# A graph kernel's sorting stage: other order of its lots, and the gate's h part made in the out-row stage

## The chip, the cores and the metric

The kernel runs on one core of a Trainium2 chip. The metric is the time of one execution in microseconds of device time, as the median of several runs. Beside it stands one profiled execution, whose instructions can be read from a trace. The engines are called PE (TensorE; PEld is its weight load), DVE (VectorE), ACT (ScalarE), POOL (GpSimd) and SP (SyncE, which here only issues DMAs).

## The reference

3125 nodes with 256 features and 100,000 edges go through four layers, each of the form `x = layernorm(x + layer(x))`. The change touches the first layer only:

```
h        = (x - mean) * rsqrt(var + eps) * gamma + beta      # statistics over the nodes
a_in     = segment_sum((h @ W_in  + b_in )[src] * iw, dst)
a_out    = segment_sum((h @ W_out + b_out)[dst] * ow, src)
xi       = concat(a_in, a_out) @ W_x2i + b_x2i
hh       = h @ W_h2h                                         # the gate's h part
i_i, i_n = split(xi);  h_i, h_n = split(hh)
gate, new = sigmoid(i_i + h_i), tanh(i_n + h_n)
h        = new + gate * (h - new)
```

The other three are a relational layer (8 edge types), an attention layer in hyperbolic space and a second relational layer. They gather rows by `src` or `dst` and sum them, too, and the change leaves them as they are.

## The kernel before

The nodes lie in T = 25 tiles of 128. The program is a row of stages, each a block of its own: the engines run their own instruction lists, wait on semaphores, and meet at the block's end, when all DMAs of the stage have landed. There is no planner; the order on each engine is the order in which the Python code emits the instructions. The first two stages matter here.

`sort_edges` (L163) brings the edges into the order of their target tile. First each edge's rank is computed (L334 to L526). Then come the lots. A lot is 14 columns of 128 edges; two lots make a group, and there are NG = 28 groups, so 56 lots. For a lot, DVE makes one-hot rows and multiplies them with the records (`give_values`: L534, L537, L541, all in one of two buffers u = n % 2), ACT makes the other half of the one-hot rows (`far`, L729 and L733), and PE multiplies 14 pairs of them (`lot`, L651), both lots of a group summing into one PSUM tile. ACT copies the sum to one of four staged slots (`take_group`, L740), and POOL writes it to the device memory with eight indirect DMAs (L807), which need the slot's earlier eight to have landed:

```
for n in range(NG):
    far(2 * n)
    if n: take_group(n - 1)
    far(2 * n + 1)
```

PE and DVE run `lot(2n)`, `lot(2n + 1)` or their values, and then, between two groups, pieces of other work: in group 0 the sums over x for the mean (L679), in groups 1 to 5 the sums of squares (L685), in groups 6 to 10 the normalization of h (L1282, a helper's line), at group 10 the product of the gate's weights (L696 to L701, copied at L592 and L594), and from group 11 on two tiles a group of the gate's h part: PE turns a tile of h over (`turn_over`, L660), DVE copies it (`turned_back`, L549), PE multiplies it with W_h2h and adds the biases (`from_h`, L668 and L670), DVE copies the product (`take_gates`, L556), and SP stores it in `gates_from_h` (L325). Two PSUM buffers and two SBUF buffers serve the tiles in turn.

`spread_rows` (L820), the out-row stage, starts with loads of the sorted records (L878). For each of 212 groups of four columns DVE makes one-hot rows (`build`, L919), PE turns them over (L1012), ACT copies them (L898), PE gathers the rows of h by a product with them (`gather`, L1022) into one of three PSUM slots `p_r`, DVE scales them into one of six slots of `rows` (`make`, L927 and L929), and POOL writes the four columns' rows out with four indirect DMAs (L1061). `make` waits until the slot's earlier rows have landed; `gather` n waits for `make` n - 3.

The h part is read much later, by `gated_update` (L1379), from the device memory.

Of the kernel before, what the change touches and what calls it, by code (L numbers as in the profile page):

```python
# [24 lines left out]
P = 128  # L25
N = 3125
E = 100000
D = 256
# [4 lines left out]
T = -(-N // P)  # L33
# [11 lines left out]
NG = EC // GC  # L45
# [117 lines left out]
def sort_edges(nc, g, a, rec_dram, h_dram, rows_dram, gate_dram):  # L163
# [5 lines left out]
    with ExitStack() as ctx:  # L169
# [87 lines left out]
        w_h = g.big[:, T * D + 12 * D:T * D + 16 * D].rearrange("p (s i) -> p s i", s=2)  # L257
# [5 lines left out]
        bias_row = later[0:3, 11 * D:11 * D + P]  # L263
        mean, rstd, var, tmp = (later[:, (11 + n) * D:(12 + n) * D] for n in range(4))
        h_turned = later[:, 5 * D:7 * D].rearrange("p (b s n) -> p b s n", b=2, s=2)
        h_made = later[:, 7 * D:11 * D].rearrange("p (b i) -> p b i", b=2)
        free, gate_in, product, copied, h_turn, h_back, h_product, h_copied = (m.sem(n) for n in (
            "free", "gate_in", "product", "copied", "h_turn", "h_back", "h_product", "h_copied"))
        gate_out = [m.sem(f"gate_out_{b}") for b in range(2)]
# [6 lines left out]
        SQUARED_AT, SCALED_AT, WEIGHTS_AT, GATES_AT = 5, 6, 10, 11  # L276
# [4 lines left out]

        def gate_tiles(n):
            return range(min(2 * (n - GATES_AT), T), min(2 * (n - GATES_AT) + 2, T)) if n >= GATES_AT else ()

        @block.sync
        def _(sp):
# [25 lines left out]
            sp.dma_start(w_h, a["L0_gnn_W_h2h"].rearrange("(s p) i -> p s i", p=P)).then_inc(gate_in, 16)  # L312
# [8 lines left out]
            sp.dma_start(gate_dram[0].ap().rearrange("(s p) i -> p s i", p=P), w_made).then_inc(gate_out[1], 16)  # L321
            sp.dma_start(gate_dram[1].ap(), b_made).then_inc(gate_out[1], 16)
            for t in range(T):
                sp.wait_ge(h_copied, t + 1)
                sp.dma_start(gate_dram[2].ap()[t * P:(t + 1) * P, :], h_made[:, t % 2, :]).then_inc(gate_out[t % 2], 16)  # L325
# [3 lines left out]
            sp.wait_ge(gate_out[0], 16 * (T // 2 + 1))  # L329
            sp.wait_ge(gate_out[1], 16 * (T // 2 + 2))  # L330
# [3 lines left out]
        def _(dve):  # L334
# [210 lines left out]
            def turned_back(t):  # L545
                dve.wait_ge(h_turn, t + 1)
                if t >= 2:
                    dve.wait_ge(h_product, t - 1)
                nc.vector.tensor_copy(h_turned[:, t % 2, :, :], total[:, t % 2, 0:2 * P].rearrange(  # L549
                    "p (s n) -> p s n", s=2)).then_inc(h_back, 1)  # L550

            def take_gates(t):
                dve.wait_ge(h_product, t + 1)
                if t >= 2:
                    dve.wait_ge(gate_out[t % 2], 16 * (t // 2) + (32 if t % 2 else 0))
                nc.vector.tensor_copy(h_made[:, t % 2, :], ranks[:, t % 2, 0, :]).then_inc(h_copied, 1)  # L556

            dve.wait_ge(weights_in, 2)
            dve.wait_ge(indexed, 1)
            for n in range(NG):  # L560
                give_values(2 * n)
                give_values(2 * n + 1)
# [25 lines left out]
                if n == WEIGHTS_AT:  # L588
                    v.did(nc.vector.tensor_copy(bias_row, g.ident[0:3, 2:3].broadcast_to([3, P])))
# [12 lines left out]
        def _(pe):  # L602
# [53 lines left out]
            def turn_over(t):  # L656
                if t >= 2:
                    pe.wait_ge(h_back, t - 1)
                for s in range(2):
                    last = nc.tensor.transpose(total[:, t % 2, s * P:(s + 1) * P], g.h[:, t, s * P:(s + 1) * P], g.ident[:])  # L660
                last.then_inc(h_turn, 1)

            def from_h(t):
                pe.wait_ge(h_back, t + 1)
                if t >= 2:
                    pe.wait_ge(h_copied, t - 1)
                for s in range(2):
                    nc.tensor.matmul(ranks[:, t % 2, 0, :], h_turned[:, t % 2, s, :], w_h[:, s, :],  # L668
                                     start=s == 0, stop=False)
                nc.tensor.matmul(ranks[:, t % 2, 0, :], bias_row, b_made, start=False, stop=True).then_inc(h_product, 1)  # L670

            for n in range(NG):
                lot(2 * n)
                lot(2 * n + 1)
# [14 lines left out]
                elif n == WEIGHTS_AT:  # L689
                    pe.wait_ge(gate_in, 16 * 9)  # L690
# [11 lines left out]
                elif n == GATES_AT:  # L702
                    pe.wait_ge(copied, 5)
                    pe.wait_ge(h_ready, 5)
                for t in gate_tiles(n):
                    turn_over(t)
                    if t:
                        from_h(t - 1)
            from_h(T - 1)

        @block.scalar
        def _(act):
# [29 lines left out]
            for n in range(NG):  # L742
# [2173 lines left out]
```

## Time and profile before

| what | value |
|---|---|
| runs of the kernel (us) | 7172.4, 7176.3, 7179.1; median 7176.3 |
| the profiled execution | 7186.5 us; span of its trace 7184.8 us |
| PE, PEld busy | 4749.4 us (66%), 3122.8 us (43%) |
| DVE busy | 3843.3 us (53%) |
| ACT busy | 1644.8 us (23%) |
| POOL busy | 4877.3 us (68%) |
| first lot's product (L651) | starts at 166.2 us |
| out-row stage's loads (L878) | start at 610.1 us |
| its first and last row DMA (L1061) | start at 636.6 and 1716.0 us |
| next stage's first gather (L1127) | starts at 1725.1 us |

A profile is one execution with all its instructions, times in us from the span's start. "Busy" is the time in which an engine works on an instruction; DMA-issuing instructions of SP don't count, the indirect DMAs of POOL do, since POOL makes their descriptors. "Issue" is time in front of an instruction in which its engine waited for nothing that the profile shows. An arrow `<-` names what ended an idle time. No engine is busy throughout, so what a stage costs is read from the stage itself.

### The profile page before, as it was taken

What the parts mean: (1) busy time and instruction counts of PE and PEld (TensorE: products, weight loads), DVE (VectorE), ACT (ScalarE), POOL (GpSimd) and SP (SyncE); (2) the same over time, 40 slices, a digit from 0 to 9 for tenths busy, and PEclk for the clock granted to TensorE, in tenths of its full rate; (3) what the DMA queues carried; (4) which work ended last, traced back from release to release, by engine and by line L of the source; (5) the groups of instructions that cost most, each with busy time, mean ns of one, the idle gap of its engine ahead of it and who ended that gap; (6) DMA issues with size and microseconds to landing.
All of it is one profiled execution on the core that took longest, in us unless ns stands there. A gap on an engine that the chain in (4) does not pass through costs nothing. (4 is left out here: it accounts for less than half of the span.)

```text
span 7184.8 us, 69881 instructions
## 1 busy us (share of the span) xinstructions
PE 4749.4 (66%) x18720; PEld 3122.8 (43%) x18720; DVE 3843.3 (53%) x9478; ACT 1644.8 (23%) x5358; POOL 4877.3 (68%) x5168
## 2 busy tenths in 40 slices
PE   4776656665777776855555547777768869555564
PEld 2654444443555554433433323333326654333343
DVE  7745444444767775633333255555558883444545
ACT  1432111112334331200000032222218872000000
POOL 3756777777777774077777627777759971777775
PEclk8887787787999998977777669999989989777776
DMA  4111222224667666433333647777778973333333
GB/s 113 46 33 61 105 105 106 105 105 151 212 210 211 212 212 111 165 105 105 105 105 105 94 80 222 220 219 220 220 173 285 299 249 145 108 105 105 105 105 94
DMA packets 410752, 1048.09 MB, mean 146 GB/s; under 512 B 139699, under 2 KB 173015, under 8 KB 403838
## 3 DMA queue, kind: packets, MB, share of 16 engines
q0 software_dynamic: 208768, 559.57, 28.1%
q1 hardware_dynamic: 201598, 484.06, 20.8%
q8 instruction: 159, 2.61, 0.2%
q14 instruction: 227, 1.86, 0.1%
HBM read 724.14 MB, written 319.14 MB: 145 GB/s over the span
## 5 line engine op out<-in xcount | busy, mean ns | idle before, releaser
L1225 POOL DMA_INDIRECT rel_rows<-relation_rows,g_rec x1656 | 1576.1, 952 | 823.8 <-issue 485.0
L1237 PE MATMUL rel_sums<-rel_rows,rel_hot 128*128 128x256 f32 x3312 | 1220.8, 533 | 909.6 <-DMA rel_rows<-relation_rows,g_rec 909.5
L1237 PEld LDWEIGHTS rel_sums<-rel_rows,rel_hot 128*128 128x128 f32 x3312 | 834.4, 264 | 1296.1 <-DMA rel_rows<-relation_rows,g_rec 1143.7
L1264 DVE TENSOR_TENSOR g_acc<-rel_sums,g_acc 128x256 f32 x1232 | 522.8, 424 | 1260.8 <-PE rel_sums L1237 853.6
L2223 POOL DMA_INDIRECT nmax_rows<-messages,g_rec x848 | 804.2, 948 | 394.4 <-issue 256.7
L1061 POOL DMA_INDIRECT rows_by_src<-spread_rows,g_rec x848 | 822.1, 969 | 284.6 <-issue 258.3
L1127 POOL DMA_INDIRECT both_rows<-batch_normed,g_rec x848 | 806.4, 951 | 263.7 <-issue 260.8
L2271 DVE TENSOR_TENSOR g_big<-nmax_short,g_big 128x512 f32 x848 | 586.7, 692 | 493.3 <-PE nmax_short L2244 444.2
L2244 PE MATMUL nmax_short<-nmax_rows,g_ident_b 128*128 128x512 bf16 x2544 | 716.2, 392 | 0.0
L1149 PE MATMUL both_sums<-both_rows,both_hot 128*128 128x257 f32 x1696 | 440.2, 404 | 287.6 <-issue 271.6
L1022 PE MATMUL spread_p_r<-g_big,spread_hot_t 128*128 x1696 | 584.8, 505 | 29.6 <-issue 27.4
L2381 POOL TENSOR_SCALAR att_hot<-g_iota,g_rec 128x128 f32<-128x128 f32 x636 | 488.3, 787 | 58.6 <-PEq L2431 44.4
L2241 PE MATMUL nmax_short<-nmax_away,nmax_minus_ident 128*128 128x512 bf16 x848 | 332.4, 392 | 294.0 <-issue 215.7
L1149 PEld LDWEIGHTS both_sums<-both_rows,both_hot 128*128 128x128 f32 x1696 | 317.2, 197 | 408.2 <-issue 346.7
L1177 DVE TENSOR_TENSOR g_big<-both_out_sums,g_big 128x257 f32 x808 | 343.7, 425 | 252.3 <-DVE g_big L1177 96.8
L1022 PEld LDWEIGHTS spread_p_r<-g_big,spread_hot_t 128*128 128x128 f32 x1696 | 414.0, 256 | 107.6 <-issue 35.6
L807 POOL DMA_INDIRECT records_by_dst<-sort_staged,sort_block_i x224 | 280.2, 1251 | 219.5 <-ACT sort_staged L740 155.4
L2404 ACT ACTIVATE att_weighted<-g_big,att_weighted 128x64 f32<-128x64 f32 x1696 | 425.0, 333 | 9.9 <-DMA g_big<-kept_rows 9.5
L1140 PE MATMUL both_out_sums<-both_out_rows,both_out_hot 128*128 128x257 f32 x1616 | 389.1, 384 | 54.5 <-ACT both_out_hot L1114 54.0
L2244 PEld LDWEIGHTS nmax_short<-nmax_rows,g_ident_b 128*128 128x128 bf16 x2544 | 254.6, 100 | 299.2 <-issue 37.9
L1247 DVE TENSOR_SCALAR rel_hot<-g_iota,g_rec 128x128 f32<-128x128 f32 x1656 | 372.1, 296 | 10.2 <-PEq L114 10.2
L927 DVE COPY spread_rows<-g_rec 128x12 f32<-128x12 f32 x212 | 38.6, 182 | 595.2 <-DMA rows_by_src<-spread_rows,g_rec 595.1
(505 smaller groups left out, 6474.7 us busy)
## 6 DMA issues: line engine op xcount, KB each, us to landing
kept_rows<-nmax_rows SPq DMA_DIRECT2D x212, 536.0 KB, 3.2
g_big<-kept_rows SPq DMA_DIRECT2D x212, 536.0 KB, 5.1
both_out_rows<-rows_by_src SPq DMA_DIRECT2D x202, 520.0 KB, 3.7
second_local_row<-local_of_edge SPq DMA_DIRECT2D x53, 512.0 KB, 7.0
rel_rows<-relation_rows,g_rec POOLq DMA_INDIRECT x1656, 2.8
relation_rows<-mix_table SPq DMA_DIRECT2D x25, 1024.0 KB, 3.9
relation_rows<-fin_table SPq DMA_DIRECT2D x25, 1024.0 KB, 3.8
rows_by_src<-spread_rows,g_rec POOLq DMA_INDIRECT x848, 2.4
```

Of the source, the lines that this page charges most:

```text
L1022: last = nc.tensor.matmul(p_r[:, r % 3, q, :], hot_t[:, r % 4, q, :], h_tiles[:, bass.ds(tiles[unit % 16], 1), :].rearrange("p t d -> p (t ...
L1061: pool.indirect_dma_start(rows_dram.ap(), bass.IndirectOffsetOnAxis(ap=g.numbers[0][:, n * GRP + q, 7:8], axis=0), rows[:, slot(r).start + ...
L1127: pool.indirect_dma_start(rows[:, slot(n).start + q, 0:D], None, h_dram.ap(), bass.IndirectOffsetOnAxis(ap=g.numbers[0][:, n * GRP + q, 0: ...
L1149: last = nc.tensor.matmul(sums[:, unit % 4, 0:width], hot[:, j, :], rows[:, j, :], start=of == 0, stop=of == GRAIN[0] - 1)
L1225: pool.indirect_dma_start(rows[:, slot(n).start + q, 0:words], None, table, bass.IndirectOffsetOnAxis(ap=g.numbers[k][:, n * GRP + q, word ...
L1237: last = nc.tensor.matmul(sums[:, unit % slots, 0:width], hot[:, j, :], rows[:, j, :], start=of == 0, stop=of == GRAIN[k] - 1)
L1264: nc.vector.tensor_tensor(at, sums[:, unit % slots, 0:width], at, ALU.add).then_inc(added, 1)
L2223: pool.indirect_dma_start(rows[:, n % RING * GRP + q, :], None, msg_dram.ap(), bass.IndirectOffsetOnAxis(ap=g.numbers[0][:, n * GRP + q, 0 ...
L2244: last = nc.tensor.matmul(short[:, q, :, :], g.ident_b[:], halves[:, j, :, part].unsqueeze(2).broadcast_to([P, H, P]), start=False, stop=p ...
L2271: nc.vector.tensor_tensor(at, short[:, c % GRP, :, :], at, ALU.max).then_inc(taken, 1)
L2381: last = nc.gpsimd.tensor_scalar(hot[:, n % RING, q - 1, :], g.iota[:], g.rec[0][:, n * GRP + q, 2:3], None, ALU.is_equal)
L2404: last_one = nc.scalar.activation(weighted[:, to, h * DH:(h + 1) * DH], head_rows[:, at, h, 0:DH], ACT.Copy, scale=weighted[:, to, D + h:D ...
```

## The change

In the sort the h part goes: `turned_back`, `take_gates`, `turn_over`, `from_h`, their semaphores and the 25 stores. DVE and ACT now prepare two lots ahead, one lot at a time, and the work between groups stands behind the first lot of its group instead of the second. In the out-row stage the rows use two of the three PSUM slots, and the third holds the h part of one tile at a time: its transposes, their copy, the products and their copy are emitted in groups 0, 2, 4 and 6 of the tile's eight, from group 4 on. The weights of h and the made biases are loaded at that stage's start, and the stores follow there.

```diff
 (sort_edges, DVE)
-            for n in range(NG):
-                give_values(2 * n)
-                give_values(2 * n + 1)
+            give_values(0)
+            give_values(1)
+
+            def between(n):
                 if n == 0:
                     dve.wait_ge(summed, 1)
...
-                for t in gate_tiles(n):
-                    turned_back(t)
-                    if t:
-                        take_gates(t - 1)
-            take_gates(T - 1)
+
+            for n in range(2 * NG):
+                if n + 2 < 2 * NG:
+                    give_values(n + 2)
+                if n % 2 == 0:
+                    between(n // 2)
 (sort_edges, PE)
-            for n in range(NG):
-                lot(2 * n)
-                lot(2 * n + 1)
+            def between(n):
                 if n == 0:
                     pe.wait_ge(x_in, 64)
...
-                for t in gate_tiles(n):
-                    turn_over(t)
-                    if t:
-                        from_h(t - 1)
-            from_h(T - 1)
+
+            for n in range(2 * NG):
+                lot(n)
+                if n % 2 == 0:
+                    between(n // 2)
 (sort_edges, ACT)
-            for n in range(NG):
-                far(2 * n)
-                if n:
-                    take_group(n - 1)
-                far(2 * n + 1)
-                if n == SCALED_AT:
+            far(0)
+            far(1)
+            for n in range(2 * NG):
+                if n % 2:
+                    take_group(n // 2)
+                if n + 2 < 2 * NG:
+                    far(n + 2)
+                if n == 2 * SCALED_AT:
                     roots.root(act, rstd[:], var[:])
-            take_group(NG - 1)
 (spread_rows)
+        p_turned = p_r[:, 2, 0, :].rearrange("p (s n) -> p s n", s=2)
+        p_made = p_r[:, 2, 2:4, :].rearrange("p q d -> p (q d)")
+        FIRST_AT, EACH = 4, 8
+        def step_of(n, at):
+            t, rest = divmod(n - FIRST_AT, EACH)
+            return t if 0 <= t < T and rest == at else None
 (spread_rows, SP, behind the loads of the records)
+            sp.dma_start(w_h[:], a["L0_gnn_W_h2h"].rearrange("(s p) i -> p s i", p=P)).then_inc(w_in, 16)
+            sp.dma_start(b_made[:], gate_dram[1].ap()).then_inc(w_in, 16)
+            for t in range(T):
+                sp.wait_ge(h_copied, t + 1)
+                sp.dma_start(gate_dram[2].ap()[t * P:(t + 1) * P, :], h_made[:]).then_inc(gate_out, 16)
+            sp.wait_ge(gate_out, 16 * T)
 (spread_rows, DVE, behind make(i, r))
-                nc.vector.tensor_tensor(rows[:, slot(r), 0:D], p_r[:, r % 3, :, :],
+                nc.vector.tensor_tensor(rows[:, slot(r), 0:D], p_r[:, n % 2, :, :],
...
+                    t = step_of(i * STURN + r, 2)
+                    if t is not None:
+                        dve.wait_ge(h_turn, t + 1)
+                        if t:
+                            dve.wait_ge(h_product, t)
+                        nc.vector.tensor_copy(h_turned[:], p_turned).then_inc(h_back, 1)
+                    t = step_of(i * STURN + r, 6)
+                    if t is not None:
+                        dve.wait_ge(h_product, t + 1)
+                        if t:
+                            dve.wait_ge(gate_out, 16 * t)
+                        nc.vector.tensor_copy(h_made[:], p_made).then_inc(h_copied, 1)
...
+            nc.vector.tensor_copy(bias_row[:], g.ident[0:3, 2:3].broadcast_to([3, P]))
...
-            dve.sem_inc(row_made, 3)
+            dve.sem_inc(row_made, 2)
 (spread_rows, PE, behind gather(i, r), which now writes p_r[:, n % 2, q, :])
+                    t = step_of(i * STURN + r, 0)
+                    if t is not None:
+                        if t:
+                            pe.wait_ge(h_back, t)
+                        for s in range(2):
+                            last = nc.tensor.transpose(p_turned[:, s, :], h_tiles[:, t, s * P:(s + 1) * P], g.ident[:])
+                        last.then_inc(h_turn, 1)
+                    t = step_of(i * STURN + r, 4)
+                    if t is not None:
+                        pe.wait_ge(w_in, 32)
+                        pe.wait_ge(h_back, t + 1)
+                        if t:
+                            pe.wait_ge(h_copied, t)
+                        for s in range(2):
+                            nc.tensor.matmul(p_made, h_turned[:, s, :], w_h[:, s, :], start=s == 0, stop=False)
+                        nc.tensor.matmul(p_made, bias_row[:], b_made[:], start=False, stop=True).then_inc(h_product, 1)
 (spread_rows, POOL)
-                    pool.wait_ge(row_made, n + 4)
+                    pool.wait_ge(row_made, n + 3)
```

## Rows read from the trace of the kernel before

**Rows 1.** The page's costliest groups; each with busy time, mean ns, idle time before.
```profile
L1061 POOL DMA_INDIRECT rows_by_src<-spread_rows,g_rec x848 | 822.1, 969 | 284.6 <-issue 258.3
...
L807 POOL DMA_INDIRECT records_by_dst<-sort_staged,sort_block_i x224 | 280.2, 1251 | 219.5 <-ACT sort_staged L740 155.4
```

**Rows 2.** The source view of line 807: durations in ns, then its waits.
```profile
L807 POOL DMA_INDIRECT records_by_dst<-sort_staged,sort_block_i x224: 955/962/7843, 176.0 to 605.5; - x112
...
  issue: 64.1, 210
```

**Rows 3.** Stretches (us): PE, PEld, DVE, ACT, POOL busy (instructions), clock, DMA, GB/s.
```profile
202.30:294.00 91.70, 75.01 (x552) 71.03 (x551) 89.04 (x80) 58.44 (x154) 74.94 (x56) 0.91 0.11 29
294.00:322.10 28.10, 23.55 (x95) 13.29 (x93) 11.23 (x14) 9.62 (x26) 22.92 (x18) 0.88 0.49 159
322.10:546.20 224.10, 172.99 (x856) 126.27 (x856) 108.01 (x119) 76.05 (x204) 129.57 (x106) 0.86 0.10 31
...
636.60:1717.00 1080.40, 640.03 (x2517) 462.21 (x2515) 455.75 (x1301) 122.53 (x209) 822.07 (x848) 0.78 0.29 105
```

**Rows 4.** Who waited for whom, 322 to 546 us: total, times, longest.
```profile
POOL records_by_dst L807 <- ACT sort_staged L740: 65.1, 10, 7.3
...
PE sort_ranks L651 <- DVE g_acc L541: 51.0, 12, 4.3
```

**Rows 5.** POOL's timeline in the sort: start, duration, and idle time before.
```profile
176.04 1.22 POOL L807 DMA_INDIRECT records_by_dst<-sort_staged,sort_block_i  x1 [69.37 <-ACT sort_staged L740]
...
202.28 1.06 POOL L807 DMA_INDIRECT records_by_dst<-sort_staged,sort_block_i  x1 [16.16 <-ACT sort_staged L740]
...
605.46 0.96 POOL L807 DMA_INDIRECT records_by_dst<-sort_staged,sort_block_i  x1 [0.30 <-issue]
```

**Rows 6.** PE's timeline at the sort's first lots.
```profile
166.25 8.60 PE L651 MATMUL sort_ranks<-g_acc,g_rec 128*128 128x128 f32 x56 [8.55 <-DVE g_acc L541]
174.69 10.96 PE L679 MATMUL sort_p_mean<-g_x,g_ones_f 128*128 128x256 f32 x50
```

**Rows 7.** Timelines of POOL and of DVE at one pair of lots.
```profile
342.29 1.03 POOL L807 DMA_INDIRECT records_by_dst<-sort_staged,sort_block_i  x1 [0.30 <-issue]
343.62 2.64 POOL L807 DMA_INDIRECT records_by_dst<-sort_staged,sort_block_i  x1 [0.30 <-issue]
...
350.04 0.96 POOL L807 DMA_INDIRECT records_by_dst<-sort_staged,sort_block_i  x1 [0.30 <-issue]
...
343.41 2.02 DVE L541 TENSOR_TENSOR g_acc<-g_rec,g_acc 128x1792 f32<-128x1792 f32 x1
...
346.88 2.02 DVE L541 TENSOR_TENSOR g_acc<-g_rec,g_acc 128x1792 f32<-128x1792 f32 x1
```

**Rows 8.** The same timelines at the pair behind the weight products.
```profile
306.24 7.84 POOL L807 DMA_INDIRECT records_by_dst<-sort_staged,sort_block_i  x1 [0.30 <-issue]
...
311.24 2.00 DVE L541 TENSOR_TENSOR g_acc<-g_rec,g_acc 128x1792 f32<-128x1792 f32 x1
```

**Rows 9.** Groups of instructions by line, to 2000 us: the h part.
```profile
L668 PE MATMUL sort_ranks<-g_big,sort_hots 128*128 128x512 f32 x100 | 47.2, 594 | 0.3 <-DVE sort_hots L549 0.3
...
L670 PE MATMUL sort_ranks<-sort_hots 3*128 3x512 f32 x50 | 28.0, 640 | 0.0
...
L556 DVE COPY sort_hots<-sort_ranks 128x512 f32<-128x512 f32 x25 | 17.3, 692 | 60.5 <-PE sort_ranks L670 60.5
...
L549 DVE COPY sort_hots<-sort_total 128x256 f32<-128x256 f32 x25 | 10.4, 420 | 70.0 <-PE sort_total L660 70.0
...
L660 PE MATMUL sort_total<-g_ident,g_big 128*128 128x128 f32 x50 | 10.0, 285 | 0.0
```

**Rows 10.** Timelines of POOL and of DVE at a copy out of PSUM.
```profile
489.38 0.96 POOL L807 DMA_INDIRECT records_by_dst<-sort_staged,sort_block_i  x1 [0.30 <-issue]
...
489.29 0.69 DVE L556 COPY sort_hots<-sort_ranks 128x512 f32<-128x512 f32 x1 [2.35 <-PE sort_ranks L670]
```

**Rows 11.** Groups of instructions by line, 637 to 1717 us: the out-row stage.
```profile
L927 DVE COPY spread_rows<-g_rec 128x12 f32<-128x12 f32 x211 | 38.4, 182 | 595.2 <-DMA rows_by_src<-spread_rows,g_rec 595.1
```

More of the change, by code:

```diff
@@ L262, in sort_edges @@
         unit = later[0:1, 5 * D - 4:5 * D - 1]
-        bias_row = later[0:3, 11 * D:11 * D + P]
         mean, rstd, var, tmp = (later[:, (11 + n) * D:(12 + n) * D] for n in range(4))
[L265 to L269, printed above, removed]
+        free, gate_in, product, copied, gate_out = (m.sem(n) for n in (
+            "free", "gate_in", "product", "copied", "gate_out"))
         block = ctx.enter_context(nc.Block())
@@ L274, in sort_edges @@
         rest = E - full * EC
-        SQUARED_AT, SCALED_AT, WEIGHTS_AT, GATES_AT = 5, 6, 10, 11
+        SQUARED_AT, SCALED_AT, WEIGHTS_AT = 5, 6, 10
         PIECE = T // 5
@@ L280, in group_sum @@
             return ranks[:, n % 2, 1, 0:P]
-        def gate_tiles(n):
-            return range(min(2 * (n - GATES_AT), T), min(2 * (n - GATES_AT) + 2, T)) if n >= GATES_AT else ()
         @block.sync
@@ L320, in _ @@
             sp.wait_ge(copied, 5)
[L321 to L325, printed above, removed]
+            sp.dma_start(gate_dram[0].ap().rearrange("(s p) i -> p s i", p=P), w_made).then_inc(gate_out, 16)
+            sp.dma_start(gate_dram[1].ap(), b_made).then_inc(gate_out, 16)
             for r in range(STAGES):
@@ L588, in _ @@
                 if n == WEIGHTS_AT:
-                    v.did(nc.vector.tensor_copy(bias_row, g.ident[0:3, 2:3].broadcast_to([3, P])))
                     for s in range(4):
@@ L654, in lot @@
                 last.then_inc(lot_done, 1)
[L656 to L670, printed above, removed]
-            for n in range(NG):
-                lot(2 * n)
-                lot(2 * n + 1)
+            def between(n):
                 if n == 0:
@@ L689, in _ @@
                 elif n == WEIGHTS_AT:
-                    pe.wait_ge(gate_in, 16 * 9)
+                    pe.wait_ge(gate_in, 16 * 8)
                     for k in range(2):
@@ L840, in spread_rows @@
         raw = g.big[:, (T + 2) * D:(T + 2) * D + TILES * 2 * P * WORDS].rearrange("p (k j w) -> p k j w", k=TILES, w=WORDS)
+        w_h = m.sb("w_h", [P, 2, 2 * D])
+        h_turned = m.sb("h_turned", [P, 2, P])
+        h_made = m.sb("h_made", [P, 2 * D])
+        b_made = m.sb("b_made", [3, 2 * D])
+        bias_row = m.sb("bias_row", [3, P])
+        p_turned = p_r[:, 2, 0, :].rearrange("p (s n) -> p s n", s=2)
+        p_made = p_r[:, 2, 2:4, :].rearrange("p q d -> p (q d)")
+        w_in, h_turn, h_back, h_product, h_copied, gate_out = (m.sem(n) for n in (
+            "w_in", "h_turn", "h_back", "h_product", "h_copied", "gate_out"))
+        FIRST_AT, EACH = 4, 8
         raw_in = [m.sem(f"raw_in_{k}") for k in range(TILES)]
@@ L1017, in gather @@
                 pe.wait_ge(row_made, i * STURN + (r + 1))
+                n = i * STURN + r
                 for q in range(GRP):
@@ L1021, in gather @@
                         tiles[:] = tiles_of(nc, mybir.EngineType.PE, g, 0, unit)
-                    last = nc.tensor.matmul(p_r[:, r % 3, q, :], hot_t[:, r % 4, q, :],
+                    last = nc.tensor.matmul(p_r[:, n % 2, q, :], hot_t[:, r % 4, q, :],
                                             h_tiles[:, bass.ds(tiles[unit % 16], 1), :].rearrange("p t d -> p (t d)"),
@@ L2878, in build @@
         sort_edges(nc, g, a, rec_dram, h_dram, rows_dram, gate_dram)
-        spread_rows(nc, g, rec_dram, rows_dram)
+        spread_rows(nc, g, a, rec_dram, rows_dram, gate_dram)
         both_sums(nc, g, h_dram, rows_dram)
```

21 lines of the change are left out of this document (2 added, 19 removed).

## The prediction, made before the changed kernel was run

> **What bounds the kernel now.** I read the page's costliest groups first: the two groups of indirect DMAs that GpSimd (POOL) issues in the stages touched, L807 in the sort and L1061 in the spread [rows 1]. The reader is to see that between L1061's instructions stands only "issue", 258.3 us over 847 gaps, 0.305 each, with a single wait of 26.3 us ahead of the first: the spread runs at POOL's pace of 0.969 + 0.305 = 1.274 us an instruction, and 848 of them are its 1080 us. L807 is different: of its 219.5 us idle, 155.4 are waits for ScalarE's (ACT's) copy of a finished group. Then the busy times by stretch [rows 3]: in the spread DVE is busy 456 and PE 640 of 1080 us, so both have room; from 322 to 546 us, where the gate's h part is made between the lots, POOL is busy 130 and PE 173 of 224 us, and nothing is full. There POOL waits 65.1 us for groups [rows 4]. The ends are in the timeline [rows 5]: POOL's first sort DMA starts at 176.04 after an idle 69.37 us, the second group's only at 202.28, the last one ends at 606.4. The spread can't begin before all have landed: the sort ends when POOL has issued 224 DMAs, and from 176.0 to 606.4 this queue spent 280.2 busy, 64.1 in issue and 155.4 - 69.4 = 86.0 waiting for groups (sum 430.3, all of it).
>
> An instruction left alone takes 0.962 (the median) and 0.305 of issue (64.1 / 210), 1.265 us together [rows 2], so 224 would be busy 215.5 us; the other 64.7 us of L807 are slowdowns beside DVE. Where DVE works with hardly a gap, busy 89.0 of the 91.7 us from 202 to 294, POOL never stops (74.9 busy and 56 times 0.305) and issues only 56 instructions, 1.638 us each, 0.373 too many [rows 3]. Where DVE makes a pair of lots and stops, four instructions from 342.29 to 350.04 take 7.75 us for 5.06, 2.7 too many; the one that starts inside the long multiply L541 (343.41 to 345.43) ends 0.83 us after it [rows 7]. Over the gate stretch as a whole it is (129.6 - 106 x 0.962) / 12 = 2.3 a pair [rows 3], at 12 pairs [rows 4].
>
> **The change, part by part: the sort.** What goes are, for each of 25 tiles, two transposes, a product with the weights in four instructions, the bias in two, and two copies out of PSUM: 10.0 + 47.2 + 28.0 = 85.2 us of PE and 10.4 + 17.3 = 27.7 us of DVE [rows 9], each step waiting for the other engine. Two tiles stand between two groups of lots, and that is why POOL runs dry. Without them a group of lots costs DVE 2 x 3.47 = 6.95 us (from one lot's L541 at 343.41 to the next one's at 346.88) [rows 7], and PE 8.60 us at its slower [rows 6]; with two buffers, values (3.47) and products (4.3) of a lot in turn give (3.47 + 4.3) / 2 x 2 = 7.8 a group. POOL needs at least 8 x 1.265 = 10.1. So what is late next is POOL itself; four staged slots keep up to three groups, 30 us, ready for it. Even now the weight products did not stop it: from 294 to 322 us POOL was busy 22.9 us, and 18 gaps of 0.305 fill the 28.1 [rows 3]. The sum:
> - Waits of POOL for groups: 86.0 to 0.
> - First group later. Now PE makes lots 0 and 1 (8.60) and then the 50 sums over x (10.96) [rows 6]. After the change the sums stand behind lot 0: 166.25 + 4.3 + 10.96 + 4.3 = 185.8, and as now 1.2 until POOL starts (174.85 to 176.04): 187.0, which is 11.0 later. DVE waits for the same sums, but has made lot 2 by then. PE does lot 2 to 190, ten sums of squares (10.96 / 5 = 2.2) and lot 3 to some 196.5; POOL, busy with group 0 until 197 at the least, does not stop. +11.0.
> - Issue: of 224 starts 210 were gaps of issue [rows 2]; the other 13 after the first become such gaps, +4.0.
> - Slowdown beside DVE: the lots now all meet a busy POOL. DVE starts without gaps and gets ahead until the ring is full, near group 10, at about 300 us: (300 - 187) / 1.638 = 69 instructions with 0.373 more, 26. Then lots 22 to 55, 17 pairs, at 2.4 (between the gate stretch's 2.3 and the 2.7 of the rows): 41. Then once the long one of 7.84 us after the weights [rows 8], whose 6.9 are 4.5 over a pair's 2.4. Together 71.5 for 64.7 now, +6.8.
>
> Sum: -86.0 + 11.0 + 4.0 + 6.8 = -64.2. POOL ends at 187.0 + 215.5 + 68.1 + 71.5 = 542.1 for 606.4. From below the slowdown is 0.945 a lot in the second part (two instructions a lot of 3.475 us, where they would take 2.53: the gapless pace), 32 for 41 and no long one: gain 78. From above, 1.5 a lot when lots come singly (an instruction that starts in L541 ends 0.83 after its 2.02 us: it loses 2.02 + 0.83 - 0.96 = 1.9, less what had gone by), 51 for 34 of them, and four long ones for one, +13.5: gain 41.
>
> In "Who interferes with whom" the page "SBUF — State Buffer" of the Trainium skill says that a GpSimd instruction that reads SBUF is shut out by a DVE instruction with two SBUF inputs, but holds from a probe that such a tensor_tensor did not stall the DMAs that POOL issues. By the second the slowdown after the change would be nothing and the time 71.5 lower still; the trace's 2.64 us beside L541, for 0.96 alone, speaks against it [rows 7], and the measurement decides.
>
> **The spread.** Added are the same 85.2 us of PE and 27.7 of DVE, a tile in eight groups, plus a load of the h weights (512 KB) and of three bias rows, one copy of a bias row (shorter than the 0.42 us of L549 [rows 9], in DVE's idle start) and 25 stores of 256 KB from SP. None is on POOL's queue. PE would have 725 and DVE 484 of 1080 us. Each new wait sits two groups behind what releases it, so PE and DVE rarely stop there; behind such a wait stand the next group's transposes, gathers or rows. The cover is the ring of six: DVE waits 595 us for rows to land before it may make more [rows 11], so it leads POOL by five groups, 25 us, and a whole tile's chain is 3.4 us of PE and 1.1 of DVE. The lost third PSUM slot: gather n now waits for the rows of n-2, for 212 groups PE's whole work is 3.0 us each (640 / 212) and DVE's 2.15 (456 / 212) [rows 3], so a slot's round is at most 5.2 and with two slots 2.6 a group, against POOL's 4 x 1.274 = 5.1. If the cover were gone all 113 us would be paid, since POOL has no slack there. Two things could reach POOL directly: the copies out of PSUM might slow its DMAs as the lots do, and the loads might hold the first groups. For the first, the instruction at 489.38 beside such a copy took 0.96 [rows 10]: 0, at most 27.7. For the second, the weights are queued behind the four loads of the records and needed only at group 8: 0; if they shared the way, at most 512 KB of the 1.7 MB that the start's 26.3 us load, 8. Nothing is gained here either, since POOL's 848 instructions stay. The SP stores moved out of the sort ended before POOL did; they were not on its path.
>
> The profiled execution took 7186.5 us (span 7184.8 and 1.7 around it), 10.2 above the median of 7176.3 of the runs; the difference is carried over to the median: 7176.3 - 64.2 = 7112.
>
> **The rivals.**
> - A, the forecast: POOL bounds the sort to its end. 7098 to 7135 by the bounds above, 7112. Chance 0.76.
> - B, the gain is partly paid back in the spread (copies slow POOL, or the two slots make it wait): 10 to 28 us of the 64, 7122 to 7140. For it: POOL has no slack there. Against: [rows 10, 11]. 0.08.
> - C, the change doesn't do what it says: the gap of POOL was not the gate but the chain DVE, PE, ACT with its two buffers, and it stays, as 60 of the 86 us; with the 11 later start the time is 7176.3 - 26 + 11 + 4 + 6.8 = 7172. For it: in the gate stretch PE waits 51.0 us for values, in 12 stops [rows 4]. Against: from 202 to 294 us, without the gate, POOL never waited after its first group [rows 3]. 0.05.
> - D, slower: a DMA instruction that starts with the first step of a burst of lots is held to the burst's end. At 306.24 one was, 7.84 us, to 0.84 after the second L541 (313.24) [rows 8]. If every pair did that, 6.9 x 26.5 = 183 for 71.5: POOL ends at 187.0 + 215.5 + 68.1 + 183 = 653.6, the time is 7223. It decides from (606.4 - 187.0 - 215.5 - 68.1) / 26.5 = 5.1 us a pair. For it: after the change POOL is always busy when a burst begins. Against: of the twelve bursts of the gate stretch none did it, or its 106 instructions would not sum to 129.6 us [rows 3], and that one came as SP, behind the same copies, stored 1 MB of weights. 0.06.
> - E, less slowdown than 26 + 32: lots fall so that few meet an instruction's start. With none at all POOL ends at 187.0 + 215.5 + 68.1 = 470.6 and the time is 7040: 7040 to 7098. Against: [rows 3, 7]. 0.05. The probe on the Trainium skill's page "SBUF — State Buffer" ("Who interferes with whom") would be this case's far end.
>
> **How the numbers follow.** Time 7112. The range 7090 to 7140 holds A, B and the near end of E, about 0.85; C, D and most of E lie outside. A measurement of this kernel can tell 0.2%, 14 us, from no change. Faster by more than that: A, B and E, 0.76 + 0.08 + 0.05 = 0.89. Same: C, 0.05. Slower: D, 0.06.
>
> **What would show it.** Right: the waits of L807 for ACT after its first start near 0; POOL's first sort DMA near 187, its last near 542; 224 instructions at 1.55 to 1.6 us; the spread from its first to its last row DMA still 1080 us, with only "issue" between. Wrong: a wait for ACT that comes back every group (C), instructions of 5 us and more in each pair (D), L1061's mean above 0.98 or waits for rows in the middle of the spread (B).

## The result: 74.7 us faster

| | before | after |
|---|---|---|
| median of four runs, us | 7177.7 (7172.4 to 7181.2) | 7103.0 (7101.8 to 7106.4) |
| profiled execution, us (span) | 7186.5 (7184.8) | 7101.8 (7100.1) |
| POOL's first sort DMA, end of its last | 176.0, 606.4 | 186.3, 531.1 |
| first and last row DMA of the spread | 636.6, 1716.0 | 560.8, 1637.9 |
| first gather of the stage behind it | 1725.1 | 1647.0 |

The ratio is 0.9897 (95%: 0.988 to 0.9914). The time lies inside the range, 9 us under the forecast of 7112, and comes from the sort, as forecast. L762 is now the sort's DMA on POOL, L1067 the spread's, L521, L524 and L528 the three DVE instructions of a lot, L626 the lots on PE, L694 ACT's copy of a finished group.

The page's costliest groups of the kernel after, for [rows 1]; busy us, mean ns, then idle time before:

```profile
L1067 POOL DMA_INDIRECT rows_by_src<-spread_rows,g_rec x848 | 820.0, 967 | 283.9 <-issue 258.1
...
L762 POOL DMA_INDIRECT records_by_dst<-sort_staged,sort_block_i x224 | 276.9, 1236 | 148.0 <-ACT sort_staged L694 80.0
```

The spread's line has not moved (822.1 to 820.0 busy, 258.3 to 258.1 issue). The sort's has lost idle time, 219.5 to 148.0, and hardly any busy time, 280.2 to 276.9. The source view of the sort's line, after, for [rows 2], says which idle time went:

```profile
L762 POOL DMA_INDIRECT records_by_dst<-sort_staged,sort_block_i x224: 954/1214/2629, 186.3 to 530.2; - x112
its engine sat idle before it (us, times) until:
  ACT sort_staged L694: 80.0, 1
  issue: 68.0, 223
who waited for it (us, times):
  ACT sort_staged L694: 79.3, 13
```

There is a single wait for a group, the one ahead of the first DMA. It is now ACT that waits, 13 times, for POOL to free a staged slot: the sort has become POOL's from its first DMA to its last.

Busy times by stretch, after, for [rows 3]: length, then PE, PEld, DVE, ACT, POOL (instructions), granted clock, DMA share, GB/s:

```profile
202.30:294.00 91.70, 68.96 (x462) 61.42 (x463) 86.48 (x77) 52.23 (x138) 74.64 (x57) 0.86 0.13 34
294.00:322.10 28.10, 27.23 (x181) 20.56 (x180) 19.10 (x18) 15.58 (x43) 22.31 (x20) 0.96 0.39 124
322.10:500.00 177.90, 116.61 (x817) 113.34 (x815) 99.16 (x85) 88.57 (x240) 142.84 (x116) 0.81 0.03 6
560.80:1638.80 1078.00, 683.09 (x2717) 491.01 (x2715) 479.18 (x1351) 122.56 (x209) 819.93 (x848) 0.82 0.31 111
```

The first row is as before (57 instructions in 91.7 us, 56 then). From 322 us, where POOL issued 106 instructions in 224 us, it issues 116 in 178. The timelines of PE and POOL, after, show the start and the end, for [rows 5, 6]:

```profile
165.74 5.43 PE L626 MATMUL sort_ranks<-g_acc,g_rec 128*128 128x128 f32 x28 [8.54 <-DVE g_acc L528]
171.00 10.96 PE L636 MATMUL sort_p_mean<-g_x,g_ones_f 128*128 128x256 f32 x50
181.80 6.41 PE L626 MATMUL sort_ranks<-g_acc,g_rec 128*128 128x128 f32 x56
```
```profile
186.28 1.82 POOL L762 DMA_INDIRECT records_by_dst<-sort_staged,sort_block_i  x1 [80.00 <-ACT sort_staged L694]
...
530.18 0.96 POOL L762 DMA_INDIRECT records_by_dst<-sort_staged,sort_block_i  x1 [0.30 <-issue]
```

The sums over x stand between lot 0 and lot 1, and the first group waits for them.

### The profile page after: what moved, and what is told of

The parts are those of the page before. It is cut to its first block and busy times, and to the rows that moved or that the text cites. A ratio compares the mean times of both kernels' runs of the same rounds, so it can differ in the third digit from the quotient of the medians.

```text
span 7100.1 us, 69883 instructions
## 1 busy us (share of the span) xinstructions
PE 4692.3 (66%) x18720; PEld 3107.5 (44%) x18720; DVE 3837.9 (54%) x9478; ACT 1643.1 (23%) x5358; POOL 4860.1 (68%) x5168
## 5 line engine op out<-in xcount | busy, mean ns | idle before, releaser
L1067 POOL DMA_INDIRECT rows_by_src<-spread_rows,g_rec x848 | 820.0, 967 | 283.9 <-issue 258.1
L1012 PE MATMUL spread_p_r<-g_big,spread_hot_t 128*128 x1696 | 548.3, 480 | 358.9 <-DVE spread_rows L905 268.4
L1012 PEld LDWEIGHTS spread_p_r<-g_big,spread_hot_t 128*128 128x128 f32 x1696 | 383.7, 237 | 450.8 <-issue 388.5
L762 POOL DMA_INDIRECT records_by_dst<-sort_staged,sort_block_i x224 | 276.9, 1236 | 148.0 <-ACT sort_staged L694 80.0
L1253 DVE TENSOR_SCALAR rel_hot<-g_iota,g_rec 128x128 f32<-128x128 f32 x1656 | 370.7, 295 | 10.2 <-PEq L114 10.2
L1146 PEld LDWEIGHTS both_out_sums<-both_out_rows,both_out_hot 128*128 128x128 f32 x1616 | 308.2, 191 | 96.7 <-issue 49.9
```

The lines of the kernel that those rows point to most:

```text
L1012: last = nc.tensor.matmul(p_r[:, n % 2, q, :], hot_t[:, r % 4, q, :], h_tiles[:, bass.ds(tiles[unit % 16], 1), :].rearrange("p t d -> p (t ...
L1067: pool.indirect_dma_start(rows_dram.ap(), bass.IndirectOffsetOnAxis(ap=g.numbers[0][:, n * GRP + q, 7:8], axis=0), rows[:, slot(r).start + ...
L1146: last = nc.tensor.matmul(out_sums[:, unit % 4, 0:width], out_hot[:, j, :], out_rows[:, j, 0:width], start=of == 0, stop=of == GRAIN[1] - 1)
```

## The experiments

Seven runs and the repeat of the change came from another chip, on which the kernel before took 7190.6 and 7191.2 (two sets), 13 to 14 more than on the first; the ratios are to those. The last four are one run each beside one of before, 7177.6.

**The two halves.** The change does two things: the sort's work goes lot by lot instead of in pairs, and the gate's h part leaves the sort. The order alone, e1_order_only, on the kernel before:

```
-            for n in range(NG):
-                give_values(2 * n)
-                give_values(2 * n + 1)
...
+            for n in range(2 * NG):
+                if n + 2 < 2 * NG:
+                    give_values(n + 2)
+                if n % 2 == 0:
+                    between(n // 2)
```

> Only the order of the lots is changed; the gate's h part stays between them in the sort. Theory (the sort ends when POOL has issued its 224 DMAs; the gain is its waits for groups, caused by the h part's chain between PE and DVE): the wait ahead of the second group goes (16 us), the first group comes 10 us later, and since values are made ahead of the chain, the gate stretch's group shrinks from 18.7 us to some 15, so about half of its 65 us of waits stay: 7125 to 7160 us, about 7140. Rival (the order of the lots is what pays): all waits go, 7110 us or less, as after the whole change. Second rival (the order only matters together with the move): 7170 to 7185.

Measured: 7163.1, ratio 0.9954 (0.9937 to 0.997), 27.4 us faster. Waits and busy times from 322 to 546 us in e1_order_only, for [rows 3, 4]:

```profile
POOL records_by_dst L818 <- ACT sort_staged L750: 48.6, 11, 6.3
```
```profile
322.10:546.20 224.10, 211.63 (x1077) 146.74 (x1077) 131.95 (x139) 97.43 (x264) 144.54 (x113) 0.84 0.10 32
```

Lots in single file shorten the waits (65.1 to 48.6) but do not end them: PE is now busy 211.6 of 224.1 us where it was busy 173.0, with the h part's products between the lots. The gate's work itself, not only its place in the order, kept POOL from its groups.

The move alone, e2_move_only, on the kernel after:

```
-            for n in range(2 * NG):
-                lot(n)
-                if n % 2 == 0:
-                    between(n // 2)
+            for n in range(NG):
+                lot(2 * n)
+                lot(2 * n + 1)
+                between(n)
```

> Only the h part is moved to the out-row stage; the lots keep the old order. Theory: POOL starts at 176, waits 16 us ahead of the second group as before the change, then never again, and with 62 us of slowdown ends near 538: 6 to 8 us after the whole change, so about 7110 us. Rival (order pays at least half): 7135 us or more. Also open: whether the one DMA instruction of 7.84 us behind the weight products comes again; if the start of a burst of lots causes it, it comes again with this order, if a coincidence with the store's traffic of that one execution, it need not.

Measured: 7128.7, ratio 0.9914 (0.9898 to 0.9931), 61.9 us faster. POOL's first sort DMA starts at 176.1 as before the change, two waits of 16.4 us together are left behind it (16.1 for the second group, the sums over x again), and one instruction of 7.86 us comes back. POOL ends at 541.4.

The whole change once more on that chip, without an edit:

> The changed kernel itself, for comparison on the same chip. Expected ratio to the kernel before: 0.9897 as measured first, within 0.0015.

Measured: 7114.7, ratio 0.9893 (0.9878 to 0.9908), 76.5 us faster; POOL starts at 187.8 and ends at 533.9. So most of the gain is the move's. The order adds 7.5 us to it in the sort, within the 6 to 8 expected: it removes the 16.4 of waits and 3.3 of busy time (281.5 to 278.2), and gives 11.6 back by the later first group and 0.6 in issue. The medians of the two kernels differ by 14.0, their profiled executions by 8.5; no profile shows where the rest of the 14.0 lies.

**The spread's cover.** e3_one_slot leaves the rows one PSUM slot instead of two, so that a gather waits for the rows just before it:

```
-                nc.vector.tensor_tensor(rows[:, slot(r), 0:D], p_r[:, n % 2, :, :],
+                nc.vector.tensor_tensor(rows[:, slot(r), 0:D], p_r[:, 0, :, :],
...
-            dve.sem_inc(row_made, 2)
+            dve.sem_inc(row_made, 1)
```

> The whole change, but the rows use one PSUM slot instead of two in the out-row stage. Theory (POOL's 5.1 us a group bound that stage with room): a round of one slot is some 2.6 us of gather, 1.4 of rows and the hand-overs, about 4.5, still under 5.1: the stage stays at 1077 us within 5, the time within 5 of the change's 7103. By the prediction's own upper bound for a round (5.2) it would be up to 20 us longer. Rival (the PSUM slots are the hidden bound): the stage grows by 100 us or more.

Measured: 7119.0, ratio 0.9901 (0.9881 to 0.9921); the change itself has 0.9893. The source view of the spread's DMA in e3_one_slot:

```profile
L1067 POOL DMA_INDIRECT rows_by_src<-spread_rows,g_rec x848: 956/960/1452, 563.0 to 1637.8; - x170
its engine sat idle before it (us, times) until:
  issue: 254.7, 836
  DVE spread_rows L905: 29.8, 12
who waited for it (us, times):
  DVE spread_rows L903: 450.7, 190
```

From first to last row DMA it takes 1074.8 us, where the kernel after took 1077.1. DVE's wait for rows to land shrinks from 566.1 to 450.7 us: the slots' cost is there and is paid out of that wait. The ring of six covers it, with 450 us to spare.

**The slowdown.** e4_psum_operands gives DVE's large instructions of a lot one operand in PSUM: the column one-hots, which L528 multiplies with the records, and the iota row that L521 and L524 compare with.

```
-        column_hot = early[:, 2 * LOT * P:2 * LOT * (P + B32)].rearrange("p (u q c) -> p u q c", u=2, q=LOT)
+        column_hot = total[:, :, 0:LOT * B32].rearrange("p u (q c) -> p u q c", q=LOT)
...
+            iota_p = ranks[:, 0, 0, 0:P]
+            c.step(nc.vector.tensor_copy(iota_p, g.iota[:, 0:P]))
...
-                    column_hot[:, u, :, :], g.iota[:, 0:B32].unsqueeze(1).broadcast_to([P, LOT, B32]),
+                    column_hot[:, u, :, :], iota_p[:, 0:B32].unsqueeze(1).broadcast_to([P, LOT, B32]),
```

> The whole change, but in the lots each of DVE's three instructions reads at most one operand from SBUF: the iota that is compared and the one-hot columns lie in PSUM (the weight products use two other PSUM banks for it). The arithmetic is the same. Theory (POOL's DMA instructions are held up by DVE instructions with two SBUF operands): the 61 us by which L762 is above 224 times 0.962 shrink to 5 to 10 (the normalization of h keeps two SBUF operands), POOL's last sort DMA ends near 475 to 480, the time is 7045 to 7055 us. Rival (the slowdown comes from the DMA traffic or the descriptor rings, whatever DVE does): still 531 and 7103. Second rival (reading PSUM makes DVE so slow that DVE bounds the lots): longer than 7103.

Measured: 7072.1, ratio 0.9835 (0.9818 to 0.9851), 118.5 us faster than before and 42.6 faster than the change on that chip. Groups of POOL and of DVE from 294 to 490 us in e4_psum_operands:

```profile
L767 POOL DMA_INDIRECT records_by_dst<-sort_staged,sort_block_i x149 | 142.7, 958 | 52.6 <-issue 45.1 <-ACT sort_staged L699 7.5
```
```profile
L532 DVE TENSOR_TENSOR g_acc<-sort_total,g_acc 128x1792 f32<-128x1792 f32 x33 | 66.5, 2014 | 0.0
```

DVE's multiply takes the 2.01 us that it took, and POOL beside it no longer loses anything: 958 ns is its mean. L767 is busy 225.6 us for 276.9; the 10 that remain over 215.5 lie ahead of 294 us (76 instructions, 1103 ns on average), where the squares and the normalisation of x still read two operands from SBUF. Freed, POOL runs dry once, 7.5 us; with that and a first group 1.4 us later, the last sort DMA ends at 488.5, where 475 to 480 was expected.

Is it the operand, or just another rhythm of DVE? Two pairs of kernels add one more tensor_tensor to each lot, whose result is unused. e5_extra_sbuf reads two operands from SBUF; e6_extra_psum takes one of them from PSUM:

```
+                nc.vector.tensor_tensor(unused, some[:, 0:4 * D], some[:, 4 * D:8 * D], ALU.add)
...
-                nc.vector.tensor_tensor(unused, some[:, 0:4 * D], some[:, 4 * D:8 * D], ALU.add)
+                nc.vector.tensor_tensor(unused, wide_p, some[:, 4 * D:8 * D], ALU.add)
```

> The whole change, and behind each lot's values one more DVE addition of 1024 columns (1.2 us, its result unused) that reads both operands from SBUF. DVE has room for it: 9.4 us a group against POOL's 12. Theory (two SBUF operands hold POOL's DMA instructions up, whatever the instruction is for): L762's sum of durations grows by 0.5 to 1.0 us a lot, 25 to 55 us, and the time with it: 7130 to 7160. Rival (only the broadcast multiply does it, or only the length of DVE's work counts): see the next run.

> The same addition of 1024 columns behind each lot's values, but its first operand lies in PSUM. Theory: L762 is as in the whole change (276.9 us in sum), the last sort DMA ends within 5 us of 531, no change of the time. Rival (any work of DVE beside it slows POOL): as long as with both operands in SBUF.

Measured: 7158.6 (0.9955, 0.994 to 0.997) and 7162.0 (0.9959, 0.9944 to 0.9974). Both are some 45 us slower than the change, and equal: as a test of the operand the pair failed. POOL and DVE in e6_extra_psum show why:

```profile
404.94 1.37 POOL L768 DMA_INDIRECT records_by_dst<-sort_staged,sort_block_i  x1 [0.30 <-issue]
406.61 2.63 POOL L768 DMA_INDIRECT records_by_dst<-sort_staged,sort_block_i  x1 [0.30 <-issue]
```
```profile
404.86 0.61 DVE L526 TENSOR_TENSOR g_rec<-g_iota,sort_e_dst 128x448 f32<-128x448 f32 x1
...
406.39 2.02 DVE L533 TENSOR_TENSOR g_acc<-g_rec,g_acc 128x1792 f32<-128x1792 f32 x1
408.32 1.22 DVE L536 TENSOR_TENSOR sort_hots<-sort_total,g_acc 128x1024 f32<-128x1024 f32 x1
```

An instruction of POOL that starts inside one of DVE's with both operands in SBUF ends 0.83 us after that one's end: 404.94 + 1.37 = 406.31, and L526 ended at 405.47; 406.61 + 2.63 = 409.24, and L533 ended at 408.41. The longer lot moved POOL's starts forward inside the lot's old instructions, to 0.22 us into the multiply (53 start in it, as in the kernel after, but 35 of them in its first 0.23 us, where 4 did, and they lose 70 us for 39), and none fell into the new instruction L536 but in its last 0.01 us. What was tested did not occur; what the pair shows is that the price hangs on where in DVE's instruction POOL starts.

So the pair was made again on e4_psum_operands, where nothing else in a lot slows POOL: e11_psum_then_sbuf and e12_psum_then_psum.

```
+                nc.vector.tensor_tensor(unused.rearrange("p (b n) -> p b n", b=2), some[:, 0:2 * D].unsqueeze(1).broadcast_to([P, 2, 2 * D]),
+                                        some[:, 4 * D:8 * D].rearrange("p (b n) -> p b n", b=2), ALU.add)
...
-                nc.vector.tensor_tensor(unused.rearrange("p (b n) -> p b n", b=2), some[:, 0:2 * D].unsqueeze(1).broadcast_to([P, 2, 2 * D]),
+                nc.vector.tensor_tensor(unused.rearrange("p (b n) -> p b n", b=2), wide_p.unsqueeze(1).broadcast_to([P, 2, 2 * D]),
```

> The lots' operands in PSUM, where POOL's instructions stood at 958 ns beside the lots, and behind each lot one more addition of 1024 columns with both operands in SBUF (its result unused). Theory (two SBUF operands hold up a POOL instruction that starts beside them): from 340 us on the mean rises by 0.1 to 0.3 us an instruction. Rival (the operands' place does not matter, the lots' instructions had something else): 958 ns as before.

> The same addition with its first operand in PSUM. Theory: from 340 us on POOL's instructions stay at 958 ns, whatever DVE's load. Rival (DVE's load counts, not its operands): as slow as with both in SBUF. In both of these runs DVE's longer groups (12.5 us while h is normalized) may end the sort some 20 us later than without the addition.

Measured: 7105.9 and 7079.8, one run each. Groups of POOL and of the added DVE instruction from 340 to 470 us, first e11_psum_then_sbuf:

```profile
L773 POOL DMA_INDIRECT records_by_dst<-sort_staged,sort_block_i x85 | 104.2, 1226 | 25.9 <-issue 25.9
```
```profile
L539 DVE TENSOR_TENSOR sort_hots<-g_acc 128x1024 f32<-128x1024 f32 x28 | 33.9, 1210 | 0.0
```

then e12_psum_then_psum:

```profile
L773 POOL DMA_INDIRECT records_by_dst<-sort_staged,sort_block_i x103 | 98.6, 958 | 31.4 <-issue 31.4
```
```profile
L539 DVE TENSOR_TENSOR sort_hots<-sort_ranks,g_acc 128x1024 f32<-128x1024 f32 x29 | 35.1, 1210 | 0.0
```

The added instruction takes 1210 ns in both. With both operands in SBUF POOL's instruction costs 1226 ns, with one in PSUM 958, and POOL waits for nothing but issue in either. The operand decides, not DVE's business. As expected, DVE's longer groups let POOL wait earlier in the sort: in e12_psum_then_psum it ends at 510.4, in e4_psum_operands at 488.5. "Who interferes with whom" on the page "SBUF — State Buffer" of the Trainium skill states this of two SBUF inputs and a GpSimd instruction that reads SBUF, and this pair agrees; its probe, in which tensor_tensor did not stall POOL's DMAs, differs from the measurement, and the measurement decides.

e7_psum_early adds one thing to e4_psum_operands: PE makes the sums over x ahead of lot 0 instead of behind it, so that the first group does not wait for them.

```
+            pe.wait_ge(x_in, 64)
+            pe.wait_ge(holes_placed, 1)
+            for t in range(T):
+                last = nc.tensor.matmul(p_mean[:, 0, 0:D], g.ones_f[:], g.x[:, t, :], start=t == 0, stop=t == T - 1)
+            last.then_inc(summed, 1)
...
             def between(n):
                 if n == 0:
-                    pe.wait_ge(x_in, 64)
...
+                    pass
```

> The lots' operands in PSUM, and the 50 sums over x stand ahead of lot 0 on PE, which idles there for 8.5 us, instead of behind it. Theory: lot 0 starts 5 us later, but POOL's first sort DMA comes at 179 instead of 187.7, and since its groups take at least 8 times 1.26 us, all that follows moves by the 8 us: the last sort DMA ends near 480; the time is 8 us below that of the operands in PSUM alone, some 52 us below the change, ratio to the kernel before 0.982 to 0.983. Rival (DVE bounds the first ten groups anyway): no gain over 0.9835.

Measured: 7066.6, ratio 0.9826 (0.9812 to 0.9839): 124.6 us faster than before and 48.1 faster than the change on that chip. POOL starts at 179.0 instead of 187.7 and ends at 483.3 instead of 488.5. Of the 8.7 us at the start, which were expected to last to the end, 5.2 are left there: the later wait grows from 7.5 to 10.1 us, and the busy time by 0.9. It is the fastest version here, 5.5 us below e4_psum_operands, though the intervals of the two ratios overlap.

**The long instruction.** In e2_move_only, as in [rows 8], one instruction is held through a whole pair of lots. Timelines of POOL and of DVE there:

```profile
306.29 7.86 POOL L757 DMA_INDIRECT records_by_dst<-sort_staged,sort_block_i  x1 [0.30 <-issue]
```
```profile
305.69 0.68 DVE L565 COPY sort_hots<-sort_p_mean 3x512 f32<-3x512 f32 x1 [3.78 <-PE sort_p_mean L654]
306.30 0.60 DVE L521 TENSOR_TENSOR g_rec<-g_iota,sort_e_dst 128x448 f32<-128x448 f32 x1
...
311.31 2.01 DVE L528 TENSOR_TENSOR g_acc<-g_rec,g_acc 128x1792 f32<-128x1792 f32 x1
```

It ends at 314.15, 0.83 after the sixth DVE instruction of the pair (313.32). Two causes were at hand: SP's store of the weights behind the same copies, or POOL and DVE starting in the same instant. e9_store_late, on e2_move_only, holds the store back to the sort's end; e10_burst_later puts a small DVE instruction ahead of the pair:

```
+            sp.wait_ge(lot_done, 2 * NG)
             sp.dma_start(gate_dram[0].ap().rearrange("(s p) i -> p s i", p=P), w_made).then_inc(gate_out, 16)
...
                     nc.vector.tensor_copy(b_made, p_mean[0:3, 0, :]).then_inc(copied, 1)
+                    nc.vector.memset(later[:, 5 * D:6 * D], 0.0)
```

> The move alone with the lots' old order, which has shown the 7.84 us instruction again; here SP stores the gate's 1 MB of weights only behind the last lot. If the store's traffic causes the long instruction, the longest one is now 2.6 us and L757's sum falls by 5 to 7 us from 281.5. If its start together with a burst of lots causes it, one of 7.8 us stays.

> The move alone with the lots' old order, and a DVE memset of 256 columns ahead of the burst behind the weight products, so that the burst begins some 0.2 us after POOL's instruction instead of with it; the store stays where it was. If the common start causes the long instruction, it is gone (2.6 us at most). If the store causes it, it stays.

Measured: 7114.8 and 7114.3, one run each. POOL's line in e9_store_late and in e10_burst_later:

```profile
309.08 7.86 POOL L758 DMA_INDIRECT records_by_dst<-sort_staged,sort_block_i  x1 [0.30 <-issue]
```
```profile
306.78 8.07 POOL L758 DMA_INDIRECT records_by_dst<-sort_staged,sort_block_i  x1 [0.31 <-issue]
```

With the store gone to 504 us the long instruction stays, so it is not the store. In e10_burst_later POOL's instruction starts 0.28 us ahead of the lot's first DVE instruction (307.06) and is held all the same, so the common start with a lot is not needed. Nor is it enough: in the kernel after, a POOL instruction starts together with the first of six such DVE instructions and takes 0.96:

```profile
440.84 0.96 POOL L762 DMA_INDIRECT records_by_dst<-sort_staged,sort_block_i  x1 [0.30 <-issue]
```
```profile
440.84 0.65 DVE L521 TENSOR_TENSOR g_rec<-g_iota,sort_e_dst 128x448 f32<-128x448 f32 x1 [7.46 <-PE sort_ranks L626]
```

All four cases, the kernel before among them, have this in common: POOL's instruction starts in the last 0.06 to 0.08 us of DVE's copy of the biases (L565 in the lines above), and DVE goes on without a gap. In the kernel after one starts 0.04 us before that copy's end, too, but DVE then stands idle for 2.64 us; it takes 0.96, and no sort DMA there is longer than 2.63. No run tests the copy or the gap by itself, so what sets it off stays open.

## Why the prediction came out as it did

- **Waits of POOL for groups, 86.0 to 0: right.** The only wait left is ahead of the first DMA. Rival C (the chain DVE, PE, ACT keeps POOL waiting) needed 60 of them to stay; e1_order_only and e2_move_only show that the gate's work was their main cause.
- **First group later, +11.0: right.** 176.04 to 186.28 is +10.2. Lot 0 took PE 5.43 for the 4.3 assumed, and POOL starts 4.3 behind the end of the sums (181.96) where 5.5 were assumed; the two misses cancel, and the sums' 10.96 are the term. e7_psum_early puts them ahead of lot 0 and starts POOL 8.7 earlier, of which 5.2 last to the sort's end.
- **Issue, +4.0: right.** 64.1 to 68.0, one gap more for each wait that went.
- **Slowdown beside DVE, +6.8: the step that failed.** It was to grow from 64.7 to 71.5 and measured 276.9 - 215.5 = 61.4. Up to 305 us it is 24.9, for the 26 forecast up to 300. Behind that 41 and 4.5 for a long instruction were forecast; 36.5 came, and no long instruction. The prediction had the ring full at about 300 us and the lots in pairs from there on. In fact DVE fell behind at the copies of the weights, made twelve lots without a gap from 305.0 to 347.3 us, and only then came to pairs, with idle time between. POOL's sort DMAs in the two stretches of the kernel after (length, POOL busy and instructions, granted clock, DMA share, GB/s):

```profile
304.85:348.30 43.45, 35.94 (x25) 0.99 0.07 18
352.10:473.60 121.50, 97.91 (x77) 0.80 0.03 6
```

  The first stretch lost 35.94 - 25 x 0.962 = 11.9 to twelve lots, 0.99 each, close to the 0.945 of the gapless pace that the prediction kept for its lower bound. The second lost 97.91 - 77 x 0.962 = 23.8 to ten pairs, 2.4 each, the price that was forecast; ten pairs of e2_move_only, in the old order, cost 2.4 each, too (363 to 482 us). So the pair's price was right, and what was mis-sized is the stretch without gaps and the long instruction. The timelines of POOL and of DVE of the kernel after, for [rows 7], show lots of the stretch without gaps:

```profile
341.38 1.34 POOL L762 DMA_INDIRECT records_by_dst<-sort_staged,sort_block_i  x1 [0.31 <-issue]
343.03 1.63 POOL L762 DMA_INDIRECT records_by_dst<-sort_staged,sort_block_i  x1 [0.30 <-issue]
344.96 1.23 POOL L762 DMA_INDIRECT records_by_dst<-sort_staged,sort_block_i  x1 [0.31 <-issue]
```
```profile
341.81 2.02 DVE L528 TENSOR_TENSOR g_acc<-g_rec,g_acc 128x1792 f32<-128x1792 f32 x1
...
344.28 1.08 DVE L524 TENSOR_TENSOR g_rec<-g_iota,sort_e_type 128x896 f32<-128x896 f32 x1
```

  The instruction at 343.03 ends at 344.66, 0.83 after L528 (343.83); the next at 346.19, 0.83 after L524 (345.36). Released by one lot, POOL starts late in the multiply of the next: 1.63 for it, where [rows 7] had 2.64. That is two instructions a lot. With no long instruction either, the lower bound's gain of 78 is nearer to the 75.3 measured than the forecast of 64.2 is. Laid beside each other, the two timelines have 53 of 224 instructions starting inside L528 and 50 inside L524; these lose 39.2 and 17.1, 56.3 of the 61.4. The 92 that start beside no DVE instruction take 0.96 each.
- **Spread unchanged: right, and for the reason given.** From first to last row DMA 1079.4 became 1077.1, L1067's mean 967 ns. DVE's added copies take 10.3 + 17.0 = 27.3 us and its wait for rows to land went from 595.1 to 566.1: the ring paid. Rival B asked for 10 to 28 us there; e3_one_slot could not bring them about with a second slot less. PE's added work measured 103.9 us for 85.2 (the products with the weights 781 ns each, 594 in the sort), hidden all the same: PE is busy 683 of 1078 us. That is below the 725 forecast, as the gathers took 542.8 us where they had taken 579.4, at a granted clock of 0.82 for 0.78.
- **Rival D** (a DMA held through every burst) needed 5.1 us a pair; the pairs cost 2.4. **Rival E** put the far end at 7040 to 7098: with SBUF operands it did not happen; with operands in PSUM, in e4_psum_operands, it nearly does: POOL ends at 488.5, for 470.6 in E.
- **The sum.** 10.2 - 86.0 + 3.9 - 3.3 = -75.2, and POOL ends 75.3 earlier. The stage behind the spread starts 78.1 earlier, so 2.8 came on the way there. The profiled executions differ by 84.7: the rest, 6.6, lies in stages that the change does not touch, and before's execution stood above its median. The medians differ by 74.7. That this is so close to the sort's 75.3 is partly luck, as before's four runs lie 8.8 us apart.

## What to carry to other kernels

When a queue is fed by a chain of engines, price the queue alone (duration and issue gap, times the count): what it waits beyond that is about the most a faster feed can give. Work moved to a stage bound by the same queue cost nothing here, where a ring showed a long wait for landing. What a queue's instructions lose beside another engine depends on that engine's rhythm: here 1.0 us a lot where lots follow without a gap and 1.2 where they come in pairs, in the old order and the new. So take the price from a stretch with the same rhythm, and forecast how long each rhythm lasts. Where GpSimd's DMAs run slow beside VectorE, look at the operands: one of two moved from SBUF to PSUM gave 42.6 us here, more than half of what the change itself gave.

## What the runs showed of the hardware that was not expected

- An indirect DMA instruction on POOL that starts inside a DVE tensor_tensor with both inputs in SBUF ends 0.83 us after that instruction, or takes the 0.96 of one alone where that ends later. In the kernel after 123 of 125 such starts do so within 0.03 us; the others are the sort's first DMA, 0.26 longer, and one that starts 0.03 us into DVE's instruction and takes 0.96. With one input in PSUM it takes 0.96, and DVE's instruction is no slower for it (2014 ns for 2017).
- POOL's starts fall into step with DVE's lots: one more instruction a lot, of either kind, made L768 busy 321 us for 277, by the place of the starts, as none of them lost time in the new instruction.
- One instruction was held 7.84 to 8.07 us, through six DVE instructions, in the four kernels in which POOL started one at the end of the last copy of the weight products and DVE went on without a gap to a pair of lots. The store and the common start with a lot are excluded; the cause is open.
